# Routing and scattering the last batch in two halves, and placing unread products anew, in an attention and mixture-of-experts layer

### Which function is being tuned?

```python
x = x + layernorm(attention(layernorm(x)))         # 16 heads of 16, causal
inp = layernorm(x)                                 # then, of the feed-forward layer:
x_ = w_norm * inp * rsqrt(mean(inp**2) + EPS)
probs = softmax(x_ @ w_router)                     # 32 experts
w_topk, sel = top_k(probs, 4)
pos = ...                                          # place of a choice within its expert, in token order
buf[sel, pos] = x_[tok]                            # choices with pos >= 128 are dropped
y = (silu(buf @ w_gate) * (buf @ w_up)) @ w_down   # of each expert
out[tok] += y * w_topk
sh = sigmoid(x_ @ w_shared_gate) * ((silu(x_ @ sw_gate) * (x_ @ sw_up)) @ sw_down)
x = x + layernorm(inp + out + sh)
```

### Which lines change?

The last batch's routing runs on two tiles at a time. The second pair's logits are copied after the first mask is computed. Positions are two jobs, after shared chunks 0 and 3, each with six unread products ahead of it in place of one block of ten. VectorE's gating of chunks 0 and 1 moves into the second half's routing, and GpSimd waits for slots before each half of its 16 scatters. The experts use other PSUM tiles, so that only the first down product waits for the shared expert's last PSUM tile to be read, and two unread products stand ahead of the experts in place of eight. The kernel starts with 20 products of zeros in place of 14.

```diff
@@ -102,19 +102,23 @@
 
 def shared_jobs():
 
-    return [("gu", 0), ("pos",)] + [("gu", c) for c in range(1, SC)] + [("down",)]
-
-
-def numbered(names):
-    assert len(names) % SLOTS == 0, len(names)
-    return {n: j for j, n in enumerate(names)}, len(names) // SLOTS
+
+    return [("gu", 0), ("pos", 0), ("gu", 1), ("gu", 2), ("gu", 3), ("pos", 1), ("gu", 4), ("gu", 5), ("down",)]
+
+
+def numbered(names, whole=True):
+    assert len(names) % SLOTS == 0 or not whole, len(names)
+    return {n: j for j, n in enumerate(names)}, -(-len(names) // SLOTS)
...
+LAST_JOBS, LAST_ROUNDS = numbered(shared_jobs(), whole=False)
+
+
+ROWS, HIDDEN, TURNED, OUTPUTS = 1, 2, 3, 0
...
+LINKS_LAST = 28
+LINKS_LATER = 1
...
@@ -526,10 +532,12 @@
                 batch(Phase("full", b), b, True)
             batch(Phase("end"), B - 1, True)
             pool.wait_ge(rows_moved, B)
-            pool.wait_ge(slot_ready, B)
-            nc.gpsimd.memset(eact[:, :, :, FH:FHP], 0.0).then_inc(pool_init, 1)
-            for t in range(TB):
-                dispatch(t)
+            for half in range(2):
+                pool.wait_ge(slot_ready, B + half)
+                if half == 0:
+                    nc.gpsimd.memset(eact[:, :, :, FH:FHP], 0.0).then_inc(pool_init, 1)
+                for t in (2 * half, 2 * half + 1):
+                    dispatch(t)
             pool.wait_ge(base_stored, B * 16 + FREE)
...
-            idle_zeros(ps[3], 14)
+            idle_zeros(ps[3], 20)
...
-            def positions(ph, n):
-
-                wait_free(pe, ph, "pos")
+            def positions(ph, n, tiles=(0, TB), name=("pos",)):
+
+                wait_free(pe, ph, *name)
                 if ph.jobs is LAST_JOBS:
-                    idle_work(ps_of(ph, "pos"), 10)
+                    idle_work(ps_of(ph, *name), 6)
                 pe.wait_ge(mask_ready, n)
-                z = ps_of(ph, "pos")[:, 0:TB * E]
-                mm(z, before_b[:, :], mask[:, :, :].rearrange("p t e -> p (t e)"), start=True, stop=False)
-                mm(z, ones_b[:, :], before[:, 0:TB, :].rearrange("p t e -> p (t e)"),
-                   start=False, stop=True).then_inc(filled[ph.slot("pos")], 1)
+                lo, hi = tiles
+                z = ps_of(ph, *name)[:, 0:(hi - lo) * E]
+                mm(z, before_b[:, :], mask[:, lo:hi, :].rearrange("p t e -> p (t e)"), start=True, stop=False)
+                mm(z, ones_b[:, :], before[:, lo:hi, :].rearrange("p t e -> p (t e)"),
+                   start=False, stop=True).then_inc(filled[ph.slot(*name)], 1)
...
@@ -830,8 +839,11 @@
             batch(Phase("end"), B - 1, True, False)
             ph = Phase("last")
             gate_up(ph, 0)
-            positions(ph, B)
-            for c in range(1, SC):
+            positions(ph, B, (0, TB // 2), ("pos", 0))
+            for c in range(1, 4):
+                gate_up(ph, c)
+            positions(ph, B + 1, (TB // 2, TB), ("pos", 1))
+            for c in range(4, SC):
                 gate_up(ph, c)
             down(ph)
...
-                    last = tr(bank(0, r % 2)[:, k * P:k * P + P], xe[:, r, k * P:k * P + P], ident)
+                    last = tr(bank(ROWS, r % 2)[:, k * P:k * P + P], xe[:, r, k * P:k * P + P], ident)
...
-                    last = mm(bank(1, r % 2)[:, 0:2 * F], xeT[:, r % 2, k, :], wgu_sb[e % NW][:, k, :], start=k == 0, stop=k == KH - 1)
+                    last = mm(bank(HIDDEN, r % 2)[:, 0:2 * F], xeT[:, r % 2, k, :], wgu_sb[e % NW][:, k, :], start=k == 0, stop=k == KH - 1)
...
-                    last = tr(bank(2, r % 2)[0:FHP, k * P:k * P + P], eact[:, r % 2, k, :], ident)
+                    last = tr(bank(TURNED, r % 2)[0:FHP, k * P:k * P + P], eact[:, r % 2, k, :], ident)
...
             def outputs(e, r):
+                if e == 0:
+                    wait_drained(pe, ph, "down")
                 pe.wait_ge(at_drained, e + (1 + FREE))
                 pe.wait_ge(wd_loaded[e % NW], e // NW * 16 + 16)
                 pe.wait_ge(y_ready, e + (2 * FREE - 1))
                 for k in range(2):
-                    last = mm(bank(3, r % 2)[:, 0:H], eactT[:, r % 2, k, :], wd_sb[e % NW][:, k, :], start=k == 0, stop=k == 1)
+                    last = mm(bank(OUTPUTS, r % 2)[:, 0:H], eactT[:, r % 2, k, :], wd_sb[e % NW][:, k, :], start=k == 0, stop=k == 1)
                 last.then_inc(d_full, 1)
 
-            for s in range(SLOTS):
-                pe.wait_ge(drained[s], ALL_ROUNDS + FREE)
-            idle_work(ps[3], 8)
+            for c in (3, 4, 5):
+                wait_drained(pe, ph, "gu", c)
+            wait_drained(pe, ph, "pos", 1)
+            idle_work(ps[TURNED], 2)
...
-            for b in range(B):
-                if b == B - 1:
+            for b in (1, 2, 3, 0):
+                if b == OUTPUTS:
...
-            def routed(n):
-
+            def routed(n, tiles=(0, TB)):
+
+                z = slice(*tiles)
                 act_e.wait_ge(logits_ready, n)
-                go(zx[:, :], lg[:, :, E], ACT.Exp, scale=-1.0)
-                go(ex[:, :, :], ls[:, :, :], ACT.Exp).then_inc(routed_exp, 1)
+                go(zx[:, z], lg[:, z, E], ACT.Exp, scale=-1.0)
+                go(ex[:, z, :], ls[:, z, :], ACT.Exp).then_inc(routed_exp, 1)
...
-            routed(B)
+            routed(B, (0, 2))
             act_e.wait_ge(base_stored, (B - 1) * 16 + FREE)
             block_input(B)
+            routed(B + 1, (2, 4))
             for c in range(SC):
                 gate(Phase("last"), B, c)
...
-            def routing(n, link):
-
-                link(v.tensor_reduce(rmx[:, :], lg[:, :, 0:E], AX, ALU.max))
-                v.tensor_tensor(ls[:, :, :], lg[:, :, 0:E], rmx[:, :, None].to_broadcast([P, TB, E]), ALU.subtract).then_inc(logits_ready, 1)
+            def routing(n, link, tiles=(0, TB), behind_top=None):
+
+                lo, hi = tiles
+                z = slice(lo, hi)
+                shape = [P, hi - lo, E]
+                link(v.tensor_reduce(rmx[:, z], lg[:, z, 0:E], AX, ALU.max))
+                v.tensor_tensor(ls[:, z, :], lg[:, z, 0:E], rmx[:, z, None].to_broadcast(shape), ALU.subtract).then_inc(logits_ready, 1)
                 dve.wait_ge(routed_exp, n)
-                v.tensor_scalar(zx[:, :], zx[:, :], 1.0, None, ALU.add)
-                link(v.tensor_reduce(rsum[:, :], ex[:, :, :], AX, ALU.add))
-                v.reciprocal(sig[:, :], zx[:, :])
-                link(v.reciprocal(rsum[:, :], rsum[:, :]))
-                link(v.tensor_tensor(pr[:, :, :], ex[:, :, :], rsum[:, :, None].to_broadcast([P, TB, E]), ALU.mult), alone=True)
-                for t in range(TB):
+                v.tensor_scalar(zx[:, z], zx[:, z], 1.0, None, ALU.add)
+                link(v.tensor_reduce(rsum[:, z], ex[:, z, :], AX, ALU.add))
+                v.reciprocal(sig[:, z], zx[:, z])
+                link(v.reciprocal(rsum[:, z], rsum[:, z]))
+                link(v.tensor_tensor(pr[:, z, :], ex[:, z, :], rsum[:, z, None].to_broadcast(shape), ALU.mult), alone=True)
+                for t in range(lo, hi):
                     last = v.max(top[:, t, :], pr[:, t, :])
                 link(last, alone=True)
-                for t in range(TB):
+                for t in range(lo, hi):
                     last = v.max_index(topi[:, t, :], top[:, t, :], pr[:, t, :])
                 link(last)
-                link(v.tensor_copy(idxf[:, :, :], topi[:, :, 0:TOPK]))
-                idx = idxf[:, :, :].rearrange("p t k -> p (t k)")
-                link(v.tensor_tensor(ohf, cst[:, K_EID:K_EID + E][:, None, :].to_broadcast([P, TB * TOPK, E]),
-                                     idx[:, :, None].to_broadcast([P, TB * TOPK, E]), ALU.is_equal))
+                if behind_top is not None:
+                    behind_top()
+                link(v.tensor_copy(idxf[:, z, :], topi[:, z, 0:TOPK]))
+                idx = idxf[:, z, :].rearrange("p t k -> p (t k)")
+                link(v.tensor_tensor(ohf[:, lo * TOPK:hi * TOPK, :], cst[:, K_EID:K_EID + E][:, None, :].to_broadcast([P, (hi - lo) * TOPK, E]),
+                                     idx[:, :, None].to_broadcast([P, (hi - lo) * TOPK, E]), ALU.is_equal))
                 with nc.allow_low_precision("counts of at most four"):
-                    link(v.tensor_reduce(mask[:, :, :], oh[:, :, :, :].rearrange("p t k e -> p t e k"), AX, ALU.add))
-
-                link(v.tensor_copy(before[:, 0, :], before[:, TB, :]))
-                for t in range(TB):
+                    link(v.tensor_reduce(mask[:, z, :], oh[:, z, :, :].rearrange("p t k e -> p t e k"), AX, ALU.add))
+
+                if lo == 0:
+                    link(v.tensor_copy(before[:, 0, :], before[:, TB, :]))
+                for t in range(lo, hi):
                     last = v.tensor_tensor(before[:, t + 1, :], before[:, t, :], mask[:, t, :], ALU.add)
-                    if t + 1 < TB:
+                    if t + 1 < hi:
                         link(last)
```

(75 more changed lines are left out.)

### What did one profiled run look like?

How to read it: one execution, slowest core, us unless ns; L and a number is a source line. 1 busy time by engine, 2 the same in 40 slices (tenths; PEclk the granted TensorE clock), 3 DMA queues, 4 the chain that set the end, 5 groups by cost and what they waited for, 6 DMA issues and landing times.

```text
span 552.7 us, 9151 instructions
## 1 busy us (share of the span) xinstructions
PE 507.8 (92%) x3047; PEld 368.0 (67%) x3047; DVE 352.1 (64%) x1076; ACT 264.8 (48%) x493; POOL 193.0 (35%) x281
## 2 busy tenths in 40 slices
PE   7998989899998999999899999999798999999982
PEld 3866657696666889666688966678476666777431
DVE  6597736778679677867966786758641344444137
ACT  2637752275783237578322756850520544444114
POOL 4202420211333721133372113356055355565412
PEclk8999999999999999999999999999999999999987
DMA  8991000000000210000011070096601699777674
GB/s 293 359 375 48 2 1 0 2 1 0 1 2 33 95 56 0 0 0 0 23 67 49 2 261 1 1 276 176 173 20 43 171 297 289 134 148 191 95 256 152
DMA packets 42980, 56.57 MB, mean 102 GB/s; under 512 B 4391, under 2 KB 33997, under 8 KB 42816
## 3 DMA queue, kind: packets, MB, share of 16 engines
q1 hardware_dynamic: 35264, 47.59, 27.3%
q0 software_dynamic: 7680, 8.53, 8.3%
HBM read 34.34 MB, written 26.35 MB: 110 GB/s over the span
## 4 chain that ended last, share of the span: by engine, by line
PE 45%; DVE 17%; DMA 11%; issue 5%; ACT 4%; DVEq 0%; POOL 0%; ACTq 0%; POOLq 0%; SPq 0%
PE ps L584 9%; PE ps L655 5%; PE ps L628 4%; PE ps L606 4%; DMA OT<-slots_dram 4%; DMA acc_dram<-V,tok 3%; PE ps L669 3%; PE ps L680 3%; PE ps L852 3%; DMA acc_dram<-act_sb,tok 3%; DVE stats L1162 2%; PE ps L781 2%; PE ps L708 2%; PE ps L866 2%; PE ps L713 1%
## 5 line engine op out<-in xcount | busy, mean ns | idle before, releaser
L1302 DVE TENSOR_REDUCE mx<-ps 128x4 f32<-128x1024 f32 (+2 forms) x96 | 95.1, 1040 | 21.9 <-PE ps L631 20.3
L508 POOL TENSOR_SCALAR_AFFINE_SELECT probs<-probs 128x256 f32<-128x256 f32 x128 | 50.7, 408 | 141.8 <-ACT probs L999 127.2
L486 POOL DMA_INDIRECT slots_dram<-xn,slot x64 | 63.1, 986 | 37.5 <-issue 37.5
L999 ACT ACTIVATE probs<-ps 128x896 f32<-128x896 f32 x64 | 57.5, 917 | 12.1 <-PE ps L655 10.4
L628 PE MATMUL ps<-KTe,QT 128*128 128x256 f32 (+3 forms) x128 | 44.5, 360 | 1.2 <-ACT KTo L973 1.0
L852 PE MATMUL ps<-weights,act_sb 128*128 128x352 f32 x128 | 43.3, 460 | 0.3 <-ACT act_sb L1087 0.3
L669 PE MATMUL ps<-probs,V 128*32 128x128 f32 (+3 forms) x512 | 38.6, 436 | 1.3 <-POOL probs L508 1.3
L628 PE MATMUL ps<-KTo,QT 128*128 128x256 f32 (+3 forms) x128 | 39.6, 321 | 0.0
L1087 ACT ACTIVATE act_sb<-ps,wn_sb 128x128 f32<-128x128 f32 x64 | 19.9, 364 | 37.2 <-PE ps L845 37.2
L655 PE MATMUL ps<-QT,KTe 128*128 128x512 f32 (+3 forms) x128 | 34.4, 350 | 2.8 <-ACT QT L1012 2.0
L584 PE MATMUL ps<-xnT_high,swgu_high 128*128 128x512 f32 x88 | 36.7, 417 | 0.2
(11 more groups left out here) (187 smaller groups left out, 1132.9 us busy)
## 6 DMA issues: line engine op xcount, KB each, us to landing
weights<-in_wgu SPq DMA_DIRECT2D x32, 352.0 KB, 6.0
slots_dram<-probs SPq DMA_DIRECT2D x1, 4352.0 KB, 20.6
acc_dram<-act_sb SPq DMA_DIRECT2D x2, 2176.0 KB, 21.3
OT<-slots_dram SPq DMA_DIRECT2D x32, 136.0 KB, 3.5
weights<-acc_dram SPq DMA_DIRECT2D x8, 512.0 KB, 8.4
weights<-in_wd SPq DMA_DIRECT2D x20, 192.0 KB, 6.3
probs<-in_wd SPq DMA_DIRECT2D x12, 192.0 KB, 5.2
acc_dram<-probs SPq DMA_DIRECT2D x4, 512.0 KB, 3.1
```

Source lines behind the costliest of these rows:

```text
L486: nc.gpsimd.indirect_dma_start(slots_dram, bass.IndirectOffsetOnAxis(ap=slot[:, t, k:k + 1].bitcast(u32), axis=0), xn[:, t, :], None, boun ...
L508: last = nc.gpsimd.affine_select(out=v, in_=v, compare_op=ALU.is_ge, fill=nothing, base=0, pattern=[[0, 2], [1, P]], channel_multiplier=-1)
L999: o = go(pA[c % 2][:, heads[0], :], z[:, 0:896], ACT.Exp)
L1302: v.tensor_reduce(mx[:, t, 4 * c + heads[0]:4 * c + heads[0] + n], z, AX, ALU.max).then_inc(drained[ph.slot("max", c, i)], 1)
```

### What were the times without the change?

| | |
|---|---|
| median of 3 runs | 552.98 us (551.78 to 553.3) |
| profiled execution, its own time | 555.98 us |
| its span, first to last instruction | 552.7 us |
| mean granted TensorE clock, share of full speed | 0.988 |
| busy: TensorE (PE), VectorE (DVE), ScalarE (ACT), GpSimd (POOL) | 92%, 64%, 48%, 35% |
| last batch's routing, scatters and shared expert, in the span | about 391 to 428 us |
| experts | about 428 to 520 us |

### What did the forecast say?

It took a serial chain around the change to bind, with scatters and TensorE's path equally long; 552.98 us less 4.1 (experts' rows) and 0.3 (start), rounded up for a late second half, gave 548.8 us, range 547.3 to 551.0.

### Did it help?

The edit saved 0.96% of the run time.

| | before | after |
|---|---|---|
| median | 553.13 us (551.78 to 553.3, 4 runs) | 547.36 us (545.53 to 549.24, 4 runs) |
| span of the profiled execution | 552.7 us | 543.8 us |
| its mean granted clock | 0.988 | 0.993 |

The ratio is 0.9904, with a 95% interval of 0.988 to 0.9928: faster by 1.0%, or 5.3 us, between 4.0 and 6.6 us (the two medians differ by 5.8 us, within that interval).

A forecast was written before the change was run, and what follows sets the result against it.

The forecast's parts named there:

- The forecast's terms: About 4.1 us saved up to the experts' rows, plus 0.3 us at the kernel's start.
- Scatters 4.05 us earlier, from routing on two tiles begun before the second logits: Last batch's routing: first mask at 396.2 us, half of the places about 1.6 us, slots at 399.35, 4.05 us earlier.
- The forecast's first mask (396.2) and slots (399.35): Last batch's routing: VectorE's estimated mask from the first two tiles at 396.2 us, and their slots for GpSimd at 399.35.
- The second half's slots are in time: GpSimd's scatters: second slots at about 409.5 us, eighth scatter ending at 410.5, so GpSimd should run through.
- The allowance for lateness: The sum 552.98 - 4.1 - 0.3 was rounded up to 548.8 us for a late second half.
- TensorE, not VectorE, gives the first positions their time: Routing: TensorE still busy after the 396.2 us mask; chunk 0 ends 396.08, six unread products 397.5, positions 397.75.
- The first expert's rows come last, and TensorE is ready 0.5 us earlier: Experts' start: rows arrive near 423.8 us, TensorE is ready at 423.3, so rows bind.
- 0.3 us at the start, from six more products of zeros: Kernel start: zeros fill 2.1 us idle; at 2.4 GHz the first projection takes 2.1 for 2.7 us; 0.3 us counted.
- From the experts' start the work is shifted whole: From the first rows to the kernel's end: all work moves earlier by the about 4.1 us saved.
- The rival for slower: Experts' start: idle TensorE drops to 1.2 GHz and rows' loads queue behind weights', about 555 us; chance of slower 0.05.
- The other half of that rival: Experts' start: the rows' loads queue behind the weights' loads; with the clock drop, about 555 us; chance of slower 0.05.

### Why the forecast of a gain was right, and what it missed

**The main cause.** The kernel is faster because the last batch's 16 scatters start 4.40 us earlier (first one at 399.88 us, before at 404.28), since routing two tiles at a time lets them begin before the second pair's logits are there, and because TensorE's own path into the experts was shortened along with them. The experts thus begin 4.44 to 4.49 us earlier (first weighting at 430.17 for 434.61, first transpose at 423.41 for 427.90). That the end follows the scatters is shown by making GpSimd wait for both halves' slots: the first scatter came 10.03 us later, the first transpose 10.07 us later, and the kernel took 561.34 us in place of 547.36. That TensorE's path had to go too is shown by putting back its wait for the last down products' addition and its eight unread products: scatters stayed early, the first transpose came 2.09 us later, and the kernel took 551.12 us, a ratio to the kernel before of 0.996 in place of 0.9904.

**The forecast** was 548.8 us, 4.2 us saved, in a range of 547.3 to 551.0. Measured were 547.36 us, 0.06 us above the lower end of the range, and 5.3 us saved by the ratio (4.0 to 6.6). The forecast's terms come to 4.4 us, and the traces have 4.44 to 4.49 us at the experts' start; that these are so close is partly luck, since one term was 0.12 us too large and the other 0.17 us too small. Step by step:

- *Scatters 4.05 us earlier, from routing on two tiles begun before the second logits.* Measured in the traces: 4.40 us, of which 0.47 us come from the start of the kernel, so 3.93 us for the 4.05. VectorE began the routing 3.01 us earlier, 2.5 us without the start's share, and from there to the slots it took 8.06 us in place of 9.44. The forecast's first mask (396.2) and slots (399.35) were meant without the start's shift; with it they are 395.7 and 398.9, and the trace has 395.6 and 399.0.
- *The second half's slots are in time.* Right: they were there at 409.0 us, the ninth scatter started at 410.16. The allowance for lateness, with which the sum was rounded up, wasn't needed.
- *TensorE, not VectorE, gives the first positions their time.* Right: VectorE waited 1.22 us for them, behind the shared expert's first chunk and six unread products. With those six left out of the changed kernel the first scatter and the first transpose moved 1.19 and 1.18 us forward.
- *The first expert's rows come last, and TensorE is ready 0.5 us earlier.* Right in kind: TensorE waited 1.02 us for the rows.
- *0.3 us at the start, from six more products of zeros.* Mis-sized: 0.47 us between the two traces, and with 14 zeros put back into the changed kernel the trace was 0.62 us behind it. The forecast had worked out 0.6 us for the first projection, from 2.7 and 2.1 us, and then counted half; the traces have 2.70 and 2.18 us. The two profiled executions show how the gain arises: with the 2.07 us of idling between the zeros and the first transposes cut to 0.69, the granted clock is 1.00 from 9.5 to 12.8 us, where it had fallen to 0.50.
- *From the experts' start the work is shifted whole.* This step failed for the profiled pair (the first weighting is VectorE's first multiplication of an expert's output rows by their weights): there the lead grew from 4.44 us at the first weighting to 5.73 us at the last and 8.98 us at the first statistics of the last norm (523.80 for 532.78).

**Where those 4.5 us come from.** The lengths of these two stages differ between executions of kernels whose code there is the same or nearly so. "New way into the experts" means that only the first down product waits for the shared expert's addition, with two unread products ahead of the first transposes; "old way" means that this wait and eight unread products stand ahead of the transposes:

| kernel profiled | first to last weighting | from there to the first statistics |
|---|---|---|
| before | 78.5 us | 19.6 us |
| before, new way into the experts | 78.1 | 19.0 |
| the same, eight unread products | 78.4 | 19.8 |
| after | 77.2 | 16.4 |
| after, old way into the experts | 78.4 | 18.0 |
| after, 14 zeros | 79.2 | 18.2 |
| after, no unread products ahead of the first positions | 78.7 | 18.6 |
| after, scatters held until both halves' slots are ready | 79.2 | 16.6 |

The profiled execution of the changed kernel is the fastest of eight in both columns, and was the fastest of its four runs (545.53 us). The experts' 1.3 us don't come again, so they are no effect of the change that these runs show: four variants of the changed kernel took 78.4 to 79.2 us. In the two traces 1.0 us of them is TensorE's short waits for the loads of rows: eight before, 2.2 us in all, and four after, 1.1 us.

In the end's stage a part may be an effect of the change. Of its 3.2 us, 1.5 us are shorter waiting for the second of the sums to be loaded. Before, and then after:

```profile
528.99 13.98 PE L889 MATMUL ps<-weights,cst 128*128 128x512 f32 x28 [2.04 <-DMA weights<-acc_dram]
```

```profile
521.71 12.28 PE L904 MATMUL ps<-weights,cst 128*128 128x512 f32 x28 [0.56 <-DMA weights<-acc_dram]
```

The other 1.7 us are the clock. The first sums took 3.69 us of TensorE's chain before, at a clock that had fallen, and 2.00 us after:

```profile
528.00:530.00 2.00, 1.01 (x2) 0.49 (x3) 0.00 (x0) 0.00 (x0) 0.00 (x0) 0.78 0.97 333
530.00:532.00 2.00, 2.00 (x4) 0.90 (x3) 0.00 (x0) 0.00 (x0) 0.00 (x0) 0.50 1.07 369
```

These are two windows of the kernel before. The clock fell there in all three profiled executions of kernels with the whole routing, and in none of the five with halves. It goes with that wait: TensorE idled 2.04, 1.99 and 2.00 us in the three, and 0.56 to 1.87 us in the five. The order in which TensorE adds the third sums was changed with the PSUM tiles, but the 20 unread products ahead of the sums start 6.7 us behind the last weighting with and without it. Why the wait was longer, and the clock fell, in the one kind only, and whether it would in more executions, stays open; so does whether the 0.9 us between the 4.4 us that the traces show at the experts and the 5.3 us measured is this or chance, since 4.4 us lies within the interval.

**The rival for slower was real, though it didn't come.** The forecast named TensorE's clock falling at the experts' start. In the changed kernel TensorE idled only 1.02 us behind its unread products, and the granted clock stayed at 1.00. With the same short way into the experts but the old routing, TensorE idled 3.10 us, its granted clock was 0.50 from 428 to 434 us, four gate-and-up products took 2.71 us in place of 1.45, and the kernel took 555.43 us, 0.38% more than before (0.17 to 0.59). The other half of that rival, rows' loads queueing behind the weights', didn't come: the first load took 2.08 us there and 2.11 us in the changed kernel. So one half of the change alone costs time, the other alone (with the start's zeros) gives 0.4% (0.2 to 0.6), and both together give 1.0%. The Trainium skill, "TensorE: Matmul & The Clock Gate", section "What's actually happening", describes the half rate as the default which activity lifts, and an observation that runs freely, so that the same work meets it at another phase each time. The trace agrees on the first point with the 0.50 behind 3.10 us of idling; for the second it has the 1.29 us of idling before the second router products, behind which the clock stayed at 1.00 in the changed kernel and fell to 0.50 in the one with 14 zeros.

### What carries over to other kernels?

When two paths end together, cut both in one change and test each half alone: here the shorter way for TensorE, alone, made the kernel 0.4% slower, and the earlier scatters, alone, gave less than half of the gain. A serial queue of fixed-cost issues (16 scatters at 1.285 us) is best moved by feeding its first items from part of the data, as long as the next part is ready before the queue gets to it; compare those two times in the trace. Products that nobody reads belong where the engine would idle, not ahead of a result that another engine awaits: the six ahead of the first positions cost 1.2 us of the scatters' start, though the kernel's time without them (547.11 us) doesn't show it beyond its interval.

### What did the runs show of the hardware?

- The same schedule draws different clocks. Behind 1.29 us of idling, before the second router products, the clock fell in two of the eight profiled executions. It fell with 1.86 us of idling before the experts in the one execution that had them, and stayed at 1.00 behind 1.92 us at nearly the same place in two others (the kernel before, and the changed one with TensorE's old way). In the changed kernel with 14 zeros the fall at 392 us moved the scatters by 3.8 us less the 0.7 us of the start, so by about 3.1 us. Of 23 runs of the kernel before on one chip, the ten with a mean clock up to 0.988 have a median of 554.0 us, the other 13 one of 552.3 us. A single profiled pair can thus be wrong by several us in either direction: this one showed 8.9 us for a gain of 5.3.
- Among the first 14 products of zeros, TensorE's products of 512 columns took 0.41 us each in the mean (5.70 us for 14), while the windows show a granted clock of 1.00; the 20 of the kernel after took 7.08 us, so that six more cost 1.38 us or 0.23 us each, the pace of the higher level. Five such products took 2.34 us later in the kernel before, mostly at a granted clock of 0.50, and 1.24 us in the kernel after at 1.00. So most of the first 14 ran slower than the granted clock that the windows show there.
- GpSimd kept 1.285 us for each scatter while VectorE worked on the second half's routing beside it (VectorE busy 8.5 of 19 us), the same as before the change, when VectorE was busy 3.5 of 19 us.
